# Row pairs for the values of cross attention, and rotation sums moved to GpSimd, in a decoder layer

## The diff under test

`attend2` issues each product as two matmuls of 64 rows, in partitions 0 to 63 and 64 to 127 for the two sequences of a unit, into one bank each, alternating between the two. `v2` has no zero halves any more and is written in one instruction instead of two. The two output banks become one tensor, which ScalarE rounds and VectorE subtracts from twice in a step (1,024 columns each) instead of four times (512); the units 2 and 3 follow each other. In cross attention the sums of rotations 0 to 2 move from VectorE to GpSimd (`combine`); 3 and 4 stay, with a semaphore of their own. The sine products go straight to one of three buffers (`rest[n % 3]`) that were two and one of its own before; a buffer is free once the last bfloat16 part of its earlier rotation is made. ScalarE makes the middle part of rotation 0 ahead of the high part of rotation 1.

```diff
@@ -156,11 +156,12 @@
             k2 = [sb(late, f"k2{h}", [P, HT], BF16) for h in "hml"]
-            rest = [sb(late, "rest", [P, HT])[:, :], xn[:, 1, :]]
-            v2 = [sb(late, f"v2{h}", [P, HB // 2, 2, P], F32R) for h in "hl"]
-            s2 = [sb(late, f"s2_{c}", [P, 2, 4, T]) for c in range(2)]
+            rest = [sin_part[:, :], sb(late, "rest", [P, HT])[:, :], xn[:, 1, :]]
+            v2 = [sb(late, f"v2{h}", [P, HB // 2, P], F32R) for h in "hl"]
+            with ExitStack() as scores:
+                s2 = [sb(scores, f"s2_{c}", [P, 2, 4, T]) for c in range(2)]
+            o2 = [[sb(late, f"o2{h}{i}", [P, 2 * J, 2, T], F32R) for h in "lh"][::-1] for i in range(2)]
             pT2 = [[sb(late, f"pT2{h}{i}", [P, 2, 2, P], F32R) for h in "hl"] for i in range(2)]
-            o2 = [[sb(late, f"o2{h}{i}", [P, J, P], F32R) for h in "hl"] for i in range(2)]
...
@@ -176,8 +177,10 @@
-        banks = [common.enter_context(nc.psum_tensor(f"bank{i}", [P, 512], F32)) for i in range(8)]
-        PJ, SC, TR, OU = banks[0:2], banks[2:4], banks[4:6], banks[6:8]
+        banks = [common.enter_context(nc.psum_tensor(f"bank{i}", [P, 512], F32)) for i in range(6)]
+        PJ, SC, TR = banks[0:2], banks[2:4], banks[4:6]
+        both = common.enter_context(nc.psum_tensor("both", [P, 2, 512], F32))
+        OU = [both[:, b, :] for b in range(2)]
...
@@ -380,11 +394,13 @@
-                pe.wait_ge(a2.ou_lo, count(NO * i + t + 1))
+                if t % 2 == 0:
+                    pe.wait_ge(a2.ou_lo, count(NOU * i + t // 2 + 1))
                 if t >= 2:
                     pe.wait_ge(a2.summed, count(NO * i + t - 1))
                 for j in range(J):
-                    m = passes(SC[t % 2][:, :], [h[:, j, :] for h in o2[t % 2]], [h[:, j, :] for h in wo], j == 0, j == J - 1)
+                    mine = [h[:, J * (t % 2) + j, :, :].rearrange("p b t -> p (b t)") for h in o2[t // 2]]
+                    m = passes(SC[t % 2][:, :], mine, [h[:, j, :] for h in wo], j == 0, j == J - 1)
                 m.then_inc(a2.wo, 1)
...
@@ -538,12 +554,19 @@
-                c = t // 2
-                pe.wait_ge(a2.tr_lo, count(TR2 * i + c + 2))
-                for b in range(2):
-                    m = passes(OU[t % 2][:, b * 256:(b + 1) * 256], [h[:, t, b, :] for h in v2],
-                               [h[:, t % 2, :, :].rearrange("p a c -> p (a c)") for h in pT2[c]], True, True)
-                m.then_inc(a2.ou, 1)
+                c, cols = t // 2, slice(t % 2 * 256, t % 2 * 256 + 256)
+                if t % 2 == 0:
+                    pe.wait_ge(a2.tr_lo, count(TR2 * i + c + 2))
+                if t == 2:
+                    pe.wait_ge(a2.ou_lo, count(NOU * i + 1))
+                for n, (u, v) in enumerate([(0, 0), (0, 1), (1, 0)]):
+                    for b in range(2):
+                        rows = slice(b * T, (b + 1) * T)
+                        m = nc.tensor.matmul(OU[b][:, cols], v2[u][rows, t, :],
+                                             pT2[c][v][rows, t % 2, :, :].rearrange("p a c -> p (a c)"),
+                                             start=n == 0, stop=n == 2)
+                if t % 2:
+                    m.then_inc(a2.ou, 1)
...
@@ -573,8 +596,8 @@
                     attend2(i - 1, 2)
+                    attend2(i - 1, 3)
                     projected(1)
-                    attend2(i - 1, 3)
                     projected(2)
...
@@ -716,7 +739,10 @@
             def high(a, i, hf, n, k, q):
-                act.wait_ge(a.rope, count(NROPE * i + n + 1))
+                if n < 3:
+                    act.wait_ge(a.rope, count(3 * i + n + 1))
+                else:
+                    act.wait_ge(rope_late, count(2 * i + n - 2))
                 src = rot[(n + hf) % 2][:, :]
...
@@ -737,17 +763,11 @@
                 act.wait_ge(a2.tr, count(TR2 * i + 1))
-                v = TR[0][:, :].rearrange("p (b d) -> p b d", b=4)
-                rounded(v2[0][0:64, :, 0, :], v[0:64])
-                rounded(v2[0][64:128, :, 1, :], v[64:128]).then_inc(a2.tr_hi, 1)
-
-            def out_hi(t, bank, o):
-                o = o[:, :, :].rearrange("p j (b t) -> p b j t", b=2)
-                return rounded(o, bank[:, :].rearrange("p (b j t) -> p b j t", b=2, j=J))
-
-            def out_hi2(i, t):
-                act.wait_ge(a2.ou, count(NO * i + t + 1))
-                out_hi(t, OU[t % 2], o2[t % 2][0]).then_inc(a2.ou_hi, 1)
+                rounded(v2[0][:, :, :], TR[0][:, :].rearrange("p (b d) -> p b d", b=4)).then_inc(a2.tr_hi, 1)
+
+            def out_hi2(i, c):
+                act.wait_ge(a2.ou, count(NOU * i + c + 1))
+                rounded(by_batch(o2[c][0]), attended).then_inc(a2.ou_hi, 1)
...
@@ -837,8 +857,8 @@
                 next_piece(1)
+                middle(i, hf, 0)
                 query(1)
-                middle(i, hf, 0)
                 if not first:
...
@@ -848,16 +868,13 @@
                     out_hi2(i - 1, 0)
-                    out_hi2(i - 1, 1)
                 query(3)
                 middle(i, hf, 2)
                 query(4)
                 middle(i, hf, 3)
                 if not first:
-                    out_hi2(i - 1, 2)
+                    out_hi2(i - 1, 1)
                 middle(i, hf, 4)
-                if not first:
-                    out_hi2(i - 1, 3)
                 next_piece(4)
...
@@ -1049,11 +1064,17 @@
+            def combine(i, hf, n):
+
+                m = NROPE * i + n
+                pool.wait_ge(a2.rot_a, count(2 * m + 2))
+                pool.wait_ge(a2.bank_free, count(m + 1))
+                r = rot[(n + hf) % 2][:, :]
+                nc.gpsimd.tensor_tensor(r, r, rest[n % 3], ALU.add).then_inc(a2.rope, 1)
+
             def remainder(i, hf, n):
-                if above_zero(NROPE * i + n - 1):
-                    pool.wait_ge(a2.part_l, count(NROPE * i + n - 1))
                 pool.wait_ge(a2.part_h, count(NROPE * i + n + 1))
-                src, o = rot[(n + hf) % 2][:, :], rest[(n + hf) % 2]
+                src, o = rot[(n + hf) % 2][:, :], rest[n % 3]
                 h = k2[0][:, :] if n == 0 else q2[0][:, :, n - 1, :]
...
@@ -1083,10 +1104,17 @@
                     normalize2(i - 1)
-                for n in range(NROPE):
+                combine(i, hf, 0)
+                remainder(i, hf, 0)
+                combine(i, hf, 1)
+                next_piece(0)
+                lowest(i, hf, 0)
+                remainder(i, hf, 1)
+                combine(i, hf, 2)
+                next_piece(1)
+                for n in range(2, NROPE):
+                    lowest(i, hf, n - 1)
                     remainder(i, hf, n)
-                    if n:
-                        lowest(i, hf, n - 1)
                     if n < NROPE - 1:
...
@@ -1239,7 +1267,7 @@
-            def rotate(a, i, hf, n, cos, sin):
+            def multiply(a, i, hf, n, cos, sin):
                 ps = PJ[(n + 1) % 2]
...
@@ -1248,13 +1276,18 @@
                 tt(v(r), v(ps[:, :]), cos, ALU.mult).then_inc(a.rot_a, 1)
-                if above_zero(m):
-                    dve.wait_ge(a.rope, count(m))
-                tt(v(sin_part[64:128, :]), v(ps[0:64, :]), sin[0], ALU.mult).then_inc(a.rot_a, 1)
-                tt(v(sin_part[0:64, :]), v(ps[64:128, :]), sin[1], ALU.mult).then_inc(a.bank_free, 1)
+                last_in_place = NROPE * i + (-1, 0, -2, 1, 2)[n]
+                if above_zero(last_in_place):
+                    dve.wait_ge(a.part_l, count(last_in_place))
+                tt(v(rest[n % 3][64:128, :]), v(ps[0:64, :]), sin[0], ALU.mult).then_inc(a.rot_a, 1)
+                tt(v(rest[n % 3][0:64, :]), v(ps[64:128, :]), sin[1], ALU.mult).then_inc(a.bank_free, 1)
+
+            def combine(a, i, hf, n):
+                m = NROPE * i + n
+                r = rot[(n + hf) % 2][:, :]
                 dve.wait_ge(a.rot_a, count(2 * m + 2))
                 dve.wait_ge(a.bank_free, count(m + 1))
-                tt(r, r, sin_part[:, :], ALU.add).then_inc(a.rope, 1)
+                tt(r, r, rest[n % 3], ALU.add).then_inc(rope_late, 1)
...
@@ -1267,11 +1300,11 @@
                 h, l = (v[:, :, :].rearrange("p j (b t) -> p b j t", b=2) for v in o)
-                return tt(l, bank[:, :].rearrange("p (b j t) -> p b j t", b=2, j=J), f32(h), ALU.subtract)
-
-            def out_lo2(i, t):
-                dve.wait_ge(a2.ou_hi, count(NO * i + t + 1))
-                out_lo(OU[t % 2], o2[t % 2]).then_inc(a2.ou_lo, 1)
+                return tt(l, bank, f32(h), ALU.subtract)
+
+            def out_lo2(i, c):
+                dve.wait_ge(a2.ou_hi, count(NOU * i + c + 1))
+                tt(by_batch(o2[c][1]), attended, f32(by_batch(o2[c][0])), ALU.subtract).then_inc(a2.ou_lo, 1)
...
@@ -1422,7 +1455,9 @@
                 def turn(n):
-                    rotate(a2, i, hf, n, cos, [sin[0:64], sin[64:128]])
+                    multiply(a2, i, hf, n, cos, [sin[0:64], sin[64:128]])
+                    if n > 2:
```

(34 more changed lines are left out.)

## What the kernel has to compute

```python
q = (query @ Wq).reshape(nb, q_len, H, D).transpose(0, 2, 1, 3)
k = (key @ Wk).reshape(nb, q_len, KVH, D).transpose(0, 2, 1, 3)
v = (value @ Wv).reshape(nb, q_len, KVH, D).transpose(0, 2, 1, 3)
q = q * cos + _rotate_half(q) * sin
k = k * cos + _rotate_half(k) * sin
k = jnp.repeat(k, GROUPS, axis=1)
v = jnp.repeat(v, GROUPS, axis=1)
scores = jnp.einsum('bhqd,bhkd->bhqk', q, k) / jnp.sqrt(jnp.float32(D))
scores = jnp.where(mask == 0, jnp.float32(-1000000000.0), scores)
attn = jax.nn.softmax(scores, axis=-1)
x = jnp.einsum('bhqk,bhkd->bhqd', attn, v)
x = x.transpose(0, 2, 1, 3).reshape(nb, q_len, H * D)
return x @ Wo
```

## Baseline

| what | before |
|---|---|
| median of 3 runs | 840.0 us (838.84 to 842.53) |
| the profiled execution, its own time | 842.91 us |
| its span in the profile | 841.1 us |
| TensorE (PE) busy | 743.8 us, 88% |
| VectorE (DVE) busy | 673.1 us, 80% |
| GpSimd (POOL) busy | 460.1 us, 55% |
| ScalarE (ACT) busy | 374.8 us, 45% |
| mean granted TensorE clock | 0.957 |
| from 250 to 750 us: TensorE, VectorE, GpSimd busy | 481.87, 391.09, 263.81 us |
| chain that ended last | PE 56%, DVE 27%, issue 13% |

### Profiler output for the unedited kernel

The page is one execution under the profiler, slowest core; times in us unless marked ns, Lnnn a source line. Parts: engine busy times, 40 slices in busy tenths (PEclk is TensorE's granted clock), DMA queues, the critical chain, the costliest instruction groups (busy, mean ns, idle before and its releaser), DMA issues.

```text
span 841.1 us, 14286 instructions
## 1 busy us (share of the span) xinstructions
PE 743.8 (88%) x5022; PEld 614.5 (73%) x5024; DVE 673.1 (80%) x1084; ACT 374.8 (45%) x998; POOL 460.1 (55%) x422
## 2 busy tenths in 40 slices
PE   5769897679689999999999999999989999999693
PEld 5548795467568787877878787787878777787571
DVE  6896879886896978779696877869696787869897
ACT  4577797552343334244234424433433444343332
POOL 4764656755574547347444734664473556355256
PEclk9999999979899999999999999999999999999886
DMA  8000000013122010201201020110002010000002
GB/s 307 2 1 1 2 1 16 23 64 113 57 82 76 1 51 0 75 0 50 75 0 50 0 75 0 50 52 23 19 31 75 0 50 12 0 3 23 1 9 92
DMA packets 9518, 32.80 MB, mean 39 GB/s; under 512 B 1296, under 2 KB 1424, under 8 KB 7056
## 3 DMA queue, kind: packets, MB, share of 16 engines
q1 hardware_dynamic: 9104, 31.37, 10.7%
q0 software_dynamic: 384, 1.05, 0.4%
HBM read 30.32 MB, written 2.10 MB: 39 GB/s over the span
## 4 chain that ended last, share of the span: by engine, by line
PE 56%; DVE 27%; issue 13%; ACT 1%; DMA 1%; POOL 1%; DVEq 0%; SPq 0%; POOLq 0%; ACTq 0%
PE bank L324 16%; PE bank L326 15%; PE bank L325 15%; PE bank L520 5%; DVE rope_s_sb L1254 4%; DVE rope_s_sb L1253 4%; DVE vdl_sb L1264 2%; PE bank L439 2%; DVE pT1l_sb L1330 1%; DVE pT2l_sb L1390 1%; DVE rot_sb L1250 1%; DVE stat_sb L1159 1%; DVE xn_sb L1168 1%; DVE shift_sb L1296 1%; DMA wq_raw_sb<-wq 1%
## 5 line engine op out<-in xcount | busy, mean ns | idle before, releaser
L324 PE MATMUL bank<-xTh_sb,wqh_sb 128*128 128x512 f32 (+1 forms) x320 | 123.2, 385 | 2.5 <-DVE rope_s_sb L1254 2.2
L325 PE MATMUL bank<-xTl_sb,wqh_sb 128*128 128x512 f32 (+1 forms) x320 | 121.1, 378 | 0.0
L326 PE MATMUL bank<-xTh_sb,wql_sb 128*128 128x512 f32 (+1 forms) x320 | 120.7, 377 | 0.0
L324 PE MATMUL bank<-woh_sb,o2h_sb 128*128 128x512 f32 x256 | 103.6, 405 | 1.8 <-DVE o2l_sb L1270 1.8
L325 PE MATMUL bank<-wol_sb,o2h_sb 128*128 128x512 f32 x256 | 101.5, 396 | 0.0
L326 PE MATMUL bank<-woh_sb,o2l_sb 128*128 128x512 f32 x256 | 101.3, 396 | 0.0
L651 ACT ACTIVATE q2h_sb<-rot_sb 128x512 bf16<-128x512 f32 x64 | 40.4, 631 | 136.4 <-DVE rot_sb L1257 136.4
L1257 DVE TENSOR_TENSOR rot_sb<-rot_sb,rope_s_sb 128x512 f32<-128x512 f32 x80 | 85.2, 1065 | 3.4
L1075 POOL TENSOR_TENSOR s_sb<-s_sb,rs_sb 128x512 f32<-128x512 f32 x30 | 30.7, 1044 | 93.9 <-DVE rs_sb L1386 93.9
L943 POOL TENSOR_TENSOR wol_sb<-wo_raw_sb,woh_sb 128x512 fp32r<-128x512 f32 x36 | 46.2, 1318 | 53.6 <-ACT woh_sb L651 53.6
L1280 DVE TENSOR_TENSOR x_sb<-x_sb,bank 128x512 f32<-128x512 f32 x64 | 43.9, 686 | 35.9 <-PE bank L326 35.2
(11 more groups left out here) (219 smaller groups left out, 2411.8 us busy)
## 6 DMA issues: line engine op xcount, KB each, us to landing
wq_raw_sb<-wq SPq DMA_DIRECT2D x9, 1024.0 KB, 6.9
wo_raw_sb<-wo SPq DMA_DIRECT2D x8, 1024.0 KB, 4.8
wv_raw_sb<-wv SPq DMA_DIRECT2D x9, 256.0 KB, 2.7
wk_raw_sb<-wk SPq DMA_DIRECT2D x9, 256.0 KB, 3.0
x_sb<-x SPq DMA_DIRECT2D x8, 256.0 KB, 7.4
wq_raw_sb<-ctxT SPq DMA_DIRECT2D x2, 1024.0 KB, 5.1
out<-x_sb SPq DMA_DIRECT2D x8, 256.0 KB, 2.0
s_sb<-mask SPq DMA_DIRECT2D x4, 128.0 KB, 4.9
```

Of the source, the lines that this page charges most:

```text
L324: nc.tensor.matmul(o, lhs[0], rhs[0], start=first, stop=False)
L325: nc.tensor.matmul(o, lhs[0], rhs[1], start=False, stop=False)
L326: return nc.tensor.matmul(o, lhs[1], rhs[0], start=False, stop=last)
```

## Measured

New time over old: 1.0132, so slower.

The changed kernel took 851.15 us, the median of 4 runs (851.11 to 851.43), against 839.56 us before, of 4 runs too (838.84 to 842.53): a ratio of 1.0132, with a 95% interval of 1.0107 to 1.0157. It is slower. The forecast was 820 us, in a range of 809 to 832.

A forecast was written before the change was run, and what follows sets the result against it. TensorE was taken to bound cross attention, sixteen steps of about 37.4 us. Per pair of steps, 2.8 plus 2.6 us saved less 3.2 lost gave 2.2 net, 18 us over the stage, rounded up to 820 us, range 809 to 832.

The forecast's parts named there:

- the old wait: TensorE's cross attention wait for VectorE's rounding rest of the probabilities, 20.9 us in the program, mostly goes with three sums moved.
- two halves run at once: Values times probabilities in cross attention: 64-row matmuls run two at once, 1.4 us saved a step, 22 us in all.
- the wait is in part only moved: TensorE instead waits for ScalarE's rounded attention output, behind GpSimd's third sum: 0.6 us in even steps, 2.6 in odd ones.
- The sum: Over a pair of steps: 2.8 us by pairing plus 2.6 of old waits, less 3.2: 2.2 net, 18 over the stage.
- the slow matmuls: TensorE matmuls behind the probabilities wait, 0.43 us apart instead of 0.23 for about eight, 1.6 us more; stay in odd steps.
- the ends add nothing: The first step and the tail behind the last scores were put at nothing, with no reason given.
- The way named for a slower kernel: Halves don't overlap and GpSimd's chain adds 2 us of TensorE wait per odd step: near 850 us; slower had chance 0.06.

## Review

### Why the prediction was wrong

**The main cause.** The kernel got slower since ScalarE's rounding of the attention output, and VectorE's rest of it, stand in their queues behind work that waits for GpSimd's sums. TensorE waited 31.5 us in cross attention for this output, where it had waited 19.8 us for the rest of the probabilities before and only 1.4 us for the output. So the output took 30.1 us more, all that the sums (19.6 us of old waits) and the pairs (9.6 us) gave, and the two ends of the stage added 4.8 us. With nothing changed but the places of a few instructions in the queues of ScalarE and VectorE, the changed kernel went from 851.2 to 811.0 us. With nothing moved but the first rounding of the output on ScalarE it took 841.3 us. The same effect showed a second time, in a kernel that had the sums moved and no pairs: one rounding behind a piece that waits for GpSimd made 835.0 us, and 816.7 us with that rounding ahead. The new orders were not tried with all five sums on VectorE, so what they would give the kernel before is open; it has only 1.4 us of this wait to lose. That queues of ScalarE, VectorE and GpSimd are strictly first in, first out is what the Trainium skill says in "PSUM — Partial Sum Buffer", section "Engine vs sequencer instructions"; the trace agrees, with ScalarE idle until 475.09 us beside an output that was ready from 473.67, and rounded at 477.19.

**That the old wait goes: right.** The forecast was that the wait for the probabilities mostly ends once three of five sums leave VectorE. It fell from 19.8 to 0.2 us in the stage between the first step's projections and the last step's scores. The sums moved alone made the kernel faster, 831.6 us against 840.7.

**That two halves run at once and save 1.4 us a step: right in mechanism, wrong in size.** The two 64-row matmuls start together, 0.12 us a pair. But to go from 128-row matmuls to 64-row ones and back cost about 0.4 us a block, and a step has two blocks, so 0.6 us were left. The Trainium skill, in "TensorEngine Tiling (Array Packing)", section "Key Properties", says that a change of tiling mode drains TensorE; the trace agrees, with gaps of 0.33 and 0.34 us at the ends of a block where 0.23 is the pace. Over a pair of steps this is 1.6 us less than forecast, 13 us over eight pairs.

**That the wait is in part only moved, at 0.6 us in an even step and 2.6 in an odd one: the right place and reason, too small.** The forecast was that TensorE waits less for the probabilities and then for the attention output, as ScalarE's rounding of it stands behind a query piece that needs GpSimd's third sum. This wait was 1.31 and 2.92 us, 1.0 us more over a pair, 8 us over eight. The sum gave a gain of 2.2 us a pair; with these two terms as measured it gives a loss of 0.4, and 0.3 was measured (74.8 to 75.1 us). So the step that failed is the size of these two terms: the pairs' worth, taken at 2.8 us over a pair of steps without their entry and exit, where 1.2 were measured, and the new wait, taken at 3.2 us, where 4.2 were measured. They are 21 of the 31 us between 820 and 851; the ends are 4.8, the 2 us by which the sum's 822 was rounded to 820 had no row behind them, and 3.4 lie in the profiled execution of before, which was that much above its median.

**That the slow matmuls stay in the odd steps: right.** In the changed kernel seven of the eight odd steps had a stretch at the lower granted clock, at about 1.5 us extra each. Before, only the first five had it, so nothing was gained here. In the step that the forecast read, the extra 1.6 us are six matmuls of 512 columns and four of 256, not eight of 512.

**That the ends add nothing: wrong.** The forecast put the first step and the tail behind the last scores at nothing, and gave no reason. The first step's scores waited 9.0 us for GpSimd's last query piece instead of 6.5 and began 1.9 us later; this came with the sums, as with the pairs alone the wait was 6.3 us. The tail took 2.9 us more. This came with the pairs: it lasted 52.3 us before and with the sums alone, but 54.6 with the pairs alone and 54.7 with both in the better orders. In it TensorE waited 2.16 us for the rest of the attention output instead of 0.43; the remainder of it was not run down.

**The way named for a slower kernel** was halves that don't overlap and a wait 2 us longer in each odd step, near 850 us. By its own terms this is about 860 us: 2.8 and 2 us more over a pair make a loss of 2.6 out of a gain of 2.2, 21 us over eight. The time was near 850, but by luck and not by this way: the halves overlap, and the waits were 0.3 us longer in an odd step and 0.7 in an even one.

**Why both parts together are worse than each.** Pairs alone made 845.0 us, sums alone 831.6, both 851.2. With the sums moved, the pairs bring TensorE to the output projection earlier and the output later: a unit now writes both banks, so both units are rounded at once, in 1.00 us on ScalarE and 1.22 on VectorE against 0.58 and 0.69 for the 512 columns that the first projection needs. The wait rises from 1.66 to 2.92 us in an odd step and from 0.45 to 1.31 in an even one, and behind the longest the clock fell. Over a pair of steps this is 2.1 us of waits and 1.5 of lower clock, less 1.2 by the pairs: 2.4 us, as the steps show (72.7 and 75.1 us). So the pairs cost 19.6 us in one order of the queues and gave 5.7 us in a better one. That the width of the evictions makes the difference is read from these durations, and from the kernel with the pairs alone, whose wait for the output was 7.4 us in the old orders against 1.4; wide evictions were not tried without pairs.

### What to carry to other kernels

When work moves to a slower engine, list for each in-order queue what now stands behind its result, and issue first what the bound engine needs next: here that was 40 us, more than either part of the change was worth. A packing of small matmuls should be priced with its entry and exit, 0.4 us a block here, and with the eviction that its banks force. A wait that sits on the path is often replaced by the next one in line, so lay out the schedule to the end of the step and weigh a gain by what is left of it there.

### What the runs showed of the hardware

- Two float32r matmuls of 64 rows and 256 columns on separate rows and banks start together and take 0.12 us a pair; the change between them and 128-row matmuls cost about 0.1 us in each of four gaps.
- Behind idle times of 1.77 us (before), 1.86 us (pairs alone) and 2.92 us (after) the granted clock fell to its lower level, and matmuls of 512 columns stood 0.43 us apart for some 3 us, at a loss of about 1.5 us. Behind 1.66 us (sums alone) and 0.69 us (better orders) it did not, nor in two later odd steps of before behind the same 1.77 us, so the length of the wait alone does not tell. Where waits were cut short here, most of this loss went as well.
- A sum of 128x512 in float32 took GpSimd 1.29 us and VectorE 0.69 us alone, but 0.7 to 1.8 us on VectorE where it overlapped work of GpSimd, in before 1.0 to 1.8; VectorE's products read from PSUM kept their 0.69 us there.
